# Next batch's first projections among the heads, folded shifts, a five-tile ring of turned heads and a reordered beginning

**Profile.** How to read it: one execution, slowest core, us unless ns; L and a number is a source line. 1 busy time by engine, 2 the same in 40 slices (tenths; PEclk the granted TensorE clock), 3 DMA queues, 4 the chain that set the end, 5 groups by cost and what they waited for, 6 DMA issues and landing times.

```text
span 1445.2 us, 18610 instructions
## 1 busy us (share of the span) xinstructions
PE 1364.3 (94%) x6792; PEld 1112.7 (77%) x6792; DVE 868.0 (60%) x1938; ACT 536.2 (37%) x1185; POOL 182.1 (13%) x200
## 2 busy tenths in 40 slices
PE   6889989988998779999999999999999999999997
PEld 5668867776876668888888888888888888888886
DVE  6676587487577658746547455556554546544555
ACT  2783594396278144323213123213123212212321
POOL 2222132122232125500000000000000000000000
PEclk9999999999999979999999999999999999999999
DMA  7714641860571044300011100010300101210100
GB/s 263 185 49 128 214 111 45 246 162 30 159 234 32 1 153 126 90 27 32 14 59 60 44 0 28 17 59 6 98 1 1 37 18 49 66 37 1 37 8 29
DMA packets 50987, 106.75 MB, mean 74 GB/s; under 512 B 6048, under 2 KB 11936, under 8 KB 49232
## 3 DMA queue, kind: packets, MB, share of 16 engines
q1 hardware_dynamic: 50896, 105.56, 24.3%
HBM read 73.99 MB, written 31.56 MB: 73 GB/s over the span
## 4 chain that ended last, share of the span: by engine, by line
PE 62%; DVE 1%; ACT 0%; DMA 0%; issue 0%; SPq 0%; POOLq 0%; POOL 0%; DVEq 0%
PE ring L1271 24%; PE acc L1342 24%; PE ring L1331 12%; PE ring L1295 1%; PE ring L1318 1%; PE acc L1388 1%; PE acc L1361 0%; DMA stage<-in_Wsu 0%; PE ring L1413 0%; DVE stats L1542 0%; DVE stage L1538 0%; DVE h_lo L1483 0%; DVE g_lo L1502 0%; DVE h L1496 0%; SPq L1127 0%
## 5 line engine op out<-in xcount | busy, mean ns | idle before, releaser
L1244 ACT ACTIVATE ring<-ring,b_sw 128x512 f32<-128x512 f32 x128 | 84.7, 662 | 375.7 <-PE ring L1331 375.7
L1496 DVE TENSOR_TENSOR h<-h,ring 128x512 f32<-128x512 f32 x128 | 87.5, 684 | 207.5 <-ACT ring L1244 207.4
L1271 PE MATMUL ring<-x_parts_hi,w_up_hi 128*128 128x512 f32 x512 | 201.5, 394 | 1.6 <-DVE w_up_lo L1454 1.0
L1271 PE MATMUL ring<-x_parts_lo,w_up_hi 128*128 128x512 f32 x512 | 199.9, 390 | 0.0
L1271 PE MATMUL ring<-x_parts_hi,w_up_lo 128*128 128x512 f32 x512 | 199.8, 390 | 0.0
L1230 ACT ACTIVATE h<-ring,b_up 128x512 f32<-128x512 f32 x128 | 88.2, 689 | 216.1 <-PE ring L1271 198.8
L475 ACT ACTIVATE a_probs<-a_probs,a_ntop 128x512 f32<-128x512 f32 (+3 forms) x256 | 140.5, 552 | 18.5 <-DVE a_ntop L811 17.7
L807 DVE CUSTOM_DVE_ANT_0 a_probs<-a_s,a_dist 128x512 f32<-128x512 f32 (+3 forms) x256 | 110.2, 486 | 45.8 <-PE a_s L662 44.6
L1482 DVE CAST h_hi<-h 128x512 fp32r<-128x512 f32 x128 | 54.4, 425 | 125.8 <-ACT h L1230 125.8
L1271 PEld LDWEIGHTS ring<-x_parts_hi,w_up_hi 128*128 128x128 f32 x512 | 96.5, 188 | 22.4 <-DVE w_up_lo L1454 1.8
L1271 PEld LDWEIGHTS ring<-x_parts_hi,w_up_lo 128*128 128x128 f32 x512 | 96.5, 189 | 20.4
(11 more groups left out here) (213 smaller groups left out, 2674.7 us busy)
## 6 DMA issues: line engine op xcount, KB each, us to landing
qk_parts<-a_nat SPq DMA_DIRECT2D x32, 512.0 KB, 3.1
a_stack_q<-qk_parts SPq DMA_DIRECT2D x48, 256.0 KB, 5.0
a_stack_k<-qk_parts SPq DMA_DIRECT2D x48, 256.0 KB, 6.5
wb<-expert_weights SPq DMA_DIRECT2D x48, 256.0 KB, 3.5
a_probs_t<-in_xt SPq DMA_DIRECT2D x4, 1024.0 KB, 5.0
a_x<-in_x SPq DMA_DIRECT2D x4, 1024.0 KB, 8.6
x_rows<-a_x SPq DMA_DIRECT2D x16, 256.0 KB, 6.2
stage<-x_rows SPq DMA_DIRECT2D x16, 256.0 KB, 4.9
```

The costliest lines, as they stand in the source:

```text
L1244: act.activation(z[:], z[:], ACT.Silu, bias=b_sw[:, sw_of(u), m:m + 1]).then_inc(s_silu, 1)
L1271: mm = pe.matmul(bank(c, (f"h{m}", u))[:], w_up[a][:, u, k, m * P:(m + 1) * P], xt[b][:, k, :], start=(k == 0 and n == 0), stop=(k == KT - ...
L1496: dve.tensor_tensor(h[:, m, :], h[:, m, :], bank(c, (f"z{m}", u))[:], ALU.mult).then_inc(s_zread, 1)
```

**Old kernel.**

| what | value |
|---|---|
| median of 3 runs | 1448.63 us (1447.74 to 1449.4) |
| the profiled execution, its own time | 1446.96 us |
| its span | 1445.2 us |
| PE busy | 1364.3 us (94%), 6792 matmuls |
| DVE busy | 868.0 us (60%) |
| ACT busy | 536.2 us (37%) |
| POOL busy | 182.1 us (13%) |
| DMA | 106.75 MB, mean 74 GB/s |

**Task.**

```python
def attn(x, Wqkv, bqkv, Wo, bo):
    qkv = x @ Wqkv + bqkv
    q, k, v = (heads(t) for t in jnp.split(qkv, 3, axis=-1))      # 16 heads of 32
    scores = jnp.einsum('bhid,bhjd->bhij', q, k) * scale
    scores = scores + alibi_causal_bias(s, NUM_HEADS)             # -(i-j)*slope[h], -inf above
    a = jax.nn.softmax(scores, axis=-1)
    out = jnp.einsum('bhij,bhjd->bhid', a, v).transpose(0, 2, 1, 3).reshape(b, s, H)
    return out @ Wo + bo

def xattn(x, ctx, Wq, bq, Wk, bk):
    query = jnp.einsum('bnc,dc->bnd', ctx, Wq) + bq
    key = jnp.einsum('bnc,dc->bnd', ctx, Wk) + bk
    attention = jax.nn.softmax(jnp.einsum('bnd,bmd->bnm', query, key), axis=-1)
    return jnp.einsum('bln,bmn->blm', x, attention)

x = layernorm(x + attn(x, ...))
x = layernorm(x + xattn(x, ctx_1024, ...))
x = layernorm(x + ffn(x, ...))
```

**Change tried.** It does these things in the attention half; the feed-forward half is not touched.

- The next batch's projections for the first four heads' queries and keys (24 matmuls) move from the tail into steps 7, 8, 11 and 12 of the heads. The next batch's transposed rows get a buffer of their own (`x_staged`) and are split by DVE and POOL at steps 4 to 7. The context gets its own buffer too (`craw`).
- The inverse row sums are spread over the rows in the bank `av`, from a buffer of their own (`inv_rows`), and copied from there before the product with the values writes the bank. That product comes after the step's turns instead of before them.
- The ring of exponentials shrinks from 4 to 3 heads; that of turned heads grows from 4 to 5 tiles.
- The custom DVE instruction scales by minus the slope and takes the minimum, so that its result is the shift itself. The multiplication that made `ntop` of `top` goes, and each of the four exponentials of a head waits for its own tile only.
- At the beginning, weights arrive by columns and rows by quarters in the order in which they are used; ACT makes some of the high parts; the splits of `w_x` and `Wo` move into the first batch's heads, onto DVE and POOL.

```diff
-    RING = 4
+    RING, TURNED = 3, 5
...
+        craw = sb("craw", [P, CT, S])
+        x_staged = sb("x_staged", [P, KT, S])
         inv_sb = sb("inv_sb", [P, S])
-        inv_wide = inv_sb[:].rearrange("p (t g d) -> p t g d", t=TT, g=G)
+        inv_rows = sb("inv_rows", [P, S])
+        inv_wide = inv_rows[:].rearrange("p (t g d) -> p t g d", t=TT, g=G)
...
-        probs_t = sb("probs_t", [P, G, SEEN])
+        probs_t = sb("probs_t", [P, TURNED, SEEN])
...
+        NEXT_AT = {7: [(0, 0), (0, 1)], 8: [(0, 2), (0, 3)], 11: [(1, 0), (1, 1)], 12: [(1, 2), (1, 3)]}
+        COPY_NEXT_AT = {st: tiles[-1][0] for st, tiles in NEXT_AT.items() if tiles[-1][1] == KT - 1}
+        SPLIT_NEXT_AT = {st + 2: w for st, w in COPY_NEXT_AT.items()}
+        SPLIT_X_AT, ADD_BIAS_AT = {4: 0, 5: 1, 6: 2, 7: 3}, {8: 0, 10: 1, 11: 2, 14: 3}
...
         @block.sync
-            sp.dma_start(wq_staged, io["w_qkv"][0]).then_inc(s_win[0], 16)
-            sp.dma_start(x_staged, io["xt"][0]).then_inc(s_xraw, 16)
+            load_columns(0, 0, P, 0)
+            for k in range(KT):
+                sp.dma_start(x_staged[:, k, :], io["xt"][0, :, k, :]).then_inc(s_xfirst[k], 16)
+                if k == 1:
+                    load_columns(1, 0, P, 1)
...
-            sp.dma_start(v[:], io["w_qkv"][1]).then_inc(s_win[1], 16)
-            sp.dma_start(wv_staged, io["w_qkv"][2]).then_inc(s_win[2], 16)
-            sp.dma_start(wx_staged, io["w_x"]).then_inc(s_win[3], 16)
-            sp.dma_start(x[:], io["Wo"].rearrange("(k p) n -> p k n", p=P)).then_inc(s_win[4], 16)
+            for w in range(2):
+                load_columns(w, P, 2 * P, 2 + w)
+            sp.dma_start(wv_staged, io["w_qkv"][2]).then_inc(s_win[4], 16)
+            sp.dma_start(x[:], io["Wo"].rearrange("(k p) n -> p k n", p=P)).then_inc(s_win[6], 16)
+            for w in range(2):
+                load_columns(w, 2 * P, H, 7 + w)
+            sp.dma_start(wx_staged, io["w_x"]).then_inc(s_win[5], 16)
...
         @block.gpsimd
+                    if i == 0 and 8 <= st < 8 + KT:
+                        k = st - 8
+                        pool.wait_ge(s_win[6], 16)
+                        pool.tensor_copy(w_o[0][:, k, :], x[:, k, :]).then_inc(s_wox, 1)
+                        pool.wait_ge(s_wox, k + 1)
+                        pool.tensor_tensor(w_o[1][:, k, :], x[:, k, :], w_o[0][:, k, :].bitcast(F32),
+                                           ALU.subtract).then_inc(s_wosplit, 1)
+                    if not last and st in SPLIT_NEXT_AT:
+                        low_qk(i + 1, 0, SPLIT_NEXT_AT[st])
+                    if not last and st in SPLIT_X_AT:
+                        k = SPLIT_X_AT[st]
+                        pool.wait_ge(s_xhi, KT * (i + 1) + k + 1)
+                        pool.tensor_tensor(xt[1][:, k, :], x_staged[:, k, :], xt[0][:, k, :].bitcast(F32),
+                                           ALU.subtract).then_inc(s_xlo, 1)
...
         @block.scalar
                 def exponentials(hd):
-                    act.wait_ge(s_ntop, NH * i + hd + 1)
...
-                    for t in ORDER:
+                    for n, t in enumerate(ORDER):
+                        act.wait_ge(s_ttr, TT * (NH * i + hd) + n + 1)
                         at = probs[:, hd % RING, ROW[t]:ROW[t] + (t + 1) * P]
-                        act.activation(at, at, ACT.Exp, bias=ntop[:, hd % 2, t:t + 1], scale=slope[hd],
+                        act.activation(at, at, ACT.Exp, bias=ntop[:, hd % 2, t:t + 1], scale=-1.0,
...
+                    if st in SPREAD_AT:
+                        act.wait_ge(s_spread, NG * i + SPREAD_AT[st] + 1)
...
+                        act.activation(inv_sb[:], av[:], ACT.Copy).then_inc(s_invc, 1)
                     if st in SUMS_AT:
...
                     if st < NH:
...
-                    if st in SPREAD_AT:
-                        g = SPREAD_AT[st]
-                        act.wait_ge(s_a, slots.filled(("inv", g)))
-                        act.activation(inv_sb[:], slots.bank(("inv", g))[:], ACT.Copy).then_inc(s_invc, 1)
...
                 if not last:
-                    split_x(i + 1)
-                    copy_qk(i + 1, 0, 0, slots, ("next", "q", 0))
+                    copy_qk(i + 1, 1, 0, slots, ("next", "q", 1))
                 high("at", crosst)
                 if not last:
-                    for w, g in NEXT_QK[1:]:
-                        copy_qk(i + 1, g, w, slots, ("next", "qk"[w], g))
+                    copy_qk(i + 1, 1, 1, slots, ("next", "k", 1))
...
         @block.tensor
-                    if st in USE_AT:
-                        g = USE_AT[st]
...
                     if LAG <= st < NH + LAG:
                         turn_probs(st - LAG, 0)
                         turn_probs(st - LAG, 1)
                     if LAG <= st < NH + LAG:
                         turn_probs(st - LAG, 2)
+                    if st in USE_AT:
+                        g = USE_AT[st]
+                        pe.wait_ge(s_pt0, NH * i + G * g + G)
+                        pe.wait_ge(s_pt1, 2 * (NH * i + G * g + G))
+                        pe.wait_ge(s_invc, NG * i + g + 1)
...
+                        for c in range(TT):
+                            for hh in range(G):
+                                mm = pe.matmul(av[D * hh:D * (hh + 1), c * P:S],
+                                               v[:, c, (G * g + hh) * D:(G * g + hh + 1) * D],
+                                               probs_t[:, (NH * i + G * g + hh) % TURNED, COL[c]:COL[c] + S - c * P],
+                                               start=(c == 0), stop=(c == TT - 1), skip_group_check=True)
+                        mm.then_inc(s_av, 1)
...
+                    if not last and st in NEXT_AT:
+                        for w, k in NEXT_AT[st]:
+                            if w == 0:
+                                pe.wait_ge(s_xlo, KT * (i + 1) + k + 1)
+                            project_qk_tile(slots, ("next", "qk"[w], 0), w, 0, k)
...
                 if not last:
-                    project_next_qk(i + 1, slots, NEXT_QK[:1])
+                    project_next_qk(i + 1, slots, NEXT_QK[2:3])
                 pe.wait_ge(s_px, TT * i + TT)
                 turn("at", lambda t, n: cross(t)[:, n * P:(n + 1) * P])
                 if not last:
-                    project_next_qk(i + 1, slots, NEXT_QK[1:])
+                    project_next_qk(i + 1, slots, NEXT_QK[3:])
...
             project_next_qk(0, slots, NEXT_QK)
-            pe.wait_ge(s_wq, 4)
-            project_v(slots, range(TT))
-            pe.wait_ge(s_prep, 3)
             pe.wait_ge(s_vb, 1)
...
             mm.then_inc(s_vwo, 1)
-            pe.wait_ge(s_wq, 7)
+            pe.wait_ge(s_wv, KT)
+            project_v(slots, range(TT))
+            pe.wait_ge(s_prep, 3)
...
         @block.vector
                             dve.tensor_tensor_reduce(probs[:, hd % RING, ROW[t]:ROW[t] + (t + 1) * P],
-                                                     scores[t], dist[:, S - (t + 1) * P:S], 1.0, -3e38,
-                                                     ALU.add, ALU.max, top[:, hd % 2, t:t + 1]).then_inc(s_ttr, 1)
-                        dve.wait_ge(s_ttr, TT * (NH * i + hd + 1))
-                        dve.tensor_scalar(ntop[:, hd % 2, :], top[:, hd % 2, :], -slope[hd], None,
-                                          ALU.mult).then_inc(s_ntop, 1)
+                                                     scores[t], dist[:, S - (t + 1) * P:S], -slope[hd], 3e38,
+                                                     ALU.add, ALU.min, ntop[:, hd % 2, t:t + 1]).then_inc(s_ttr, 1)
+                    if i == 0 and st == 1:
...
...
+                    if not last and st in SPLIT_X_AT:
+                        k = SPLIT_X_AT[st]
...
+                        dve.tensor_copy(xt[0][:, k, :], x_staged[:, k, :]).then_inc(s_xhi, 1)
...
                 for t in range(TT):
                     add("wo", t, s_wo)
-                    if t == 1 and not last:
-                        split_x(i + 1)
```

More of the change, by code:

```diff
@@ L135, in fillings @@
                     keys.append(("qk"[w], g))
+                if not last and st in COPY_NEXT_AT:
+                    keys.append(("next", "qk"[COPY_NEXT_AT[st]], 0))
                 if st in XQK_AT:
                     keys.append(("x", XQK_AT[st]))
-                if st in SPREAD_AT:
-                    keys.append(("inv", SPREAD_AT[st]))
             keys += [("wo", t) for t in range(TT)]
-            keys += [] if last else [("next", w, g) for g in range(2) for w in "qk"]
+            keys += [] if last else [("next", w, 1) for w in "qk"]
             keys += [("xm", t) for t in range(TT)]
@@ L148, in attention, with in_order @@
         NEXT_QK = [(w, g) for g in range(2) for w in range(2)]
+        QK_TILE, STORED = {}, {}
+        def in_order(e, g):
+            for w in range(2):
+                STORED[e, g, w] = sum(1 for b, h, u in QK_TILE if u == w and h < NG)
```

(105 more changed lines are left out.)

124 lines of the change are left out of this document (77 added, 47 removed).

**After the run.** Faster: a run takes 2.2% less time than it did.

The changed kernel takes 1415.67 us (median, 1414.7 to 1418.67) beside 1449.02 us of the kernel before in the same comparison: 33.4 us less, ratio 0.9777 with the 95% interval 0.9762 to 0.9793. The time lies inside the range of the forecast, 8 us under its likeliest value.

The account below looks back on a forecast made before the run. PE was taken to set the attention half's pace, yet idle 10.4 us of about 120 us per batch, nearly all in the heads. Gains of 16 + 3 + 6 = 25 us gave 1424 us, range 1412 to 1438 us.

Parts of the forecast that it names:

- The step on the tail: Tails of three batches: 24 matmuls of 0.225 us, 5.4 us, leave each and go into the heads' idle time.
- a tail that has fewer projections to cover the first normalization: Tails of three batches: 1 us a batch taken off the gain, as fewer projections remain to cover the first normalization.
- The step on the room in the heads: Heads: with most shift waits gone, PE's 10.4 us idle per batch should hold the extra matmuls without growing.
- The term that was mis-sized: Waits in the heads: 1 us gone per batch in three batches, perhaps 3 us in the last.
- The beginning: Start to first head: 7 us gained, less 1 us for splits that now run in the first heads: 6 us.
- an earlier first matmul by small transfers: Beginning: with rows by quarters and weights by columns, the first matmul can start some 4 us earlier.
- The strongest way to the other side: Heads: ACT's wait for the spread and DVE's row splits add 9 us a batch, near 1453 us; slower overall: 0.03.
- The forecast sum: Whole kernel: 16 us from three batches, 3 from the last, 6 from the beginning, 25 us less, so 1424 us.

**Why the prediction was right, and where its sum was short.**

The main cause of the 33.4 us is twofold, and the two halves are nearly equal. With the next batch's 24 matmuls put back into the tail alone the kernel took 1428.69 us, 13.0 us more than the changed kernel's 1415.67. With the maximum turned into the shift by a multiplication of its own again, and one wait for all four exponentials of a head, it took 1431.2 us, 15.5 us more. With both put back it took 1446.09 us, 30.4 us more, almost the time before. The rest is the beginning, 6.4 us by the first score matmul (41.0 to 34.6 us), the product with the values placed after the turns with its ring of five (10.0 us more when put back; 4.9 us if all heads had lost what those at full granted clock lost), less what other parts of the change cost.

The step on the tail was right. It said that 24 matmuls of 0.225 us, 5.4 us, leave each of three tails. The tails fell from 49.5 to 44.1 us. It then took off 1 us a batch for a tail that has fewer projections to cover the first normalization. That cost does not exist: PE is busy 43.76 of the 44.10 us of such a tail and shows no wait for the first normalization there, and a tail with the matmuls back is 49.4 us long, 5.3 us more. This term was too careful by 3 us.

The step on the room in the heads was right in its size and wrong in its reason. It said that the heads' 10.4 us of idle PE time would take in the 5.4 us once the waits for the shifts were gone. They do take them in: the moved work costs 1.3 us a batch (heads of 68.2 us with, 66.9 us without). But the waits need not go first. Without the folded shift, where the heads have 11.4 us of idle PE time before the matmuls come in instead of 7.1, the moved matmuls cost 0.4 us (72.2 against 71.8 us).

The term that was mis-sized is that of the waits, 1 us a batch and 3 us in the last, 6 us in all. The folded shift alone is worth 4.0 us a batch and 3.1 us in the last, 15.0 us in the span. The prediction took the 17.7 us of ACT's idle time before the exponentials as the whole of it, spread it over 64 heads at 0.28 us each, and expected a large part of it to be covered by others. It lay in 12 heads, 6.6 us of it in the very first, and the removed multiplication cost more than this wait: with the shift put back the wait grew by 12.1 us and the heads by 15.0 us. In the heads ACT is busy 60.3 of 68.2 us and DVE 48.8, and PE, DVE and ACT hand each head on to one another; that a delay of any of them therefore goes through is an argument, not a measurement.

Two things in the removed step can be read from the trace. One is the wait for four tiles: in the first head of each batch ACT stood idle 1.76 us, behind a multiplication of only 0.17 us, against 0.52 us in the changed kernel; 1.03 us of it passed between the end of the first tile's custom instruction and that of the fourth's. The other was overlooked in the rows of the kernel before, where 12 of 64 multiplications took 0.70 to 0.96 us: a 128x4 multiplication that takes 0.17 us at its shortest lasted up to 1.00 us when it began while POOL ran, and ACT stood idle up to 1.61 us behind it. With the shift put back these multiplications take 20.3 us over 64 heads, 9.4 us more than at 0.17 us each. The long runs alone are not the cause: the last batch had two of them (1.00 and 0.73 us) and its heads still grew by 3.1 us. How the 15 us divide between the multiplication and the one wait, no run told apart.

The heads' net gain is smaller, 1.7 to 2.0 us in a batch with the matmuls and 3.8 us in the last, 9.3 us in all where the prediction had 6. So its figure for the heads came close partly by luck: a gain that was put at least 9 us too low (the product behind the turns, counted in the same term, adds to the 15.0 us) was offset by costs that it put at nothing. These are the 1.3 us a batch of the matmuls and what the rest of the change brings: with both main parts put back, the third batch's heads were 1.6 us longer than those of before (71.8 against 70.2 us). The last batch's, which split no rows for a next batch but have the spread in the product's bank and the shorter ring of exponentials, were 0.7 us shorter (69.4 against 70.1). That points to the row splits, but the first batch's, with the splits, were only 0.6 us longer (70.6 against 70.0), and no run isolated them.

The Trainium skill, page "SBUF — State Buffer", section "SBUF: two separate sides", says that DVE and GpSimd share one pair of SBUF ports as an exclusive lock, which a DVE instruction of certain kinds and a GpSimd instruction each hold for their whole length. The trace agrees: with the shift put back, all 18 long multiplications began while POOL ran and ended 0.02 to 0.03 us after its instruction. The custom instruction that now makes the shift reads the scores from PSUM and was not held up: its 64 runs in the third batch's heads took 0.28 to 0.69 us by their four widths, and the 14 runs of 512 columns that in all heads lay wholly within an instruction of POOL took 0.69 us like the other 50. The mean over all heads is 486 ns in the kernel before and in the changed one, where POOL does more.

The beginning was forecast as 7 us less 1 us for splits that now run in the first heads. It brought 6.4 us, and the first batch's heads are as long as the others' (68.3 and 68.2 us), so the deferred splits cost nothing there. The forecast named two causes and gave the first, an earlier first matmul by small transfers, 4 us. PE's first wait did fall by 3.4 us (10.4 to 7.0), but with whole transfers put back the kernel took 1417.34 us, only 1.7 us more. The splits and the order of work are left with the larger share, 4.5 us, which was not taken apart.

The strongest way to the other side, that ACT, waiting in order for the spread before its exponentials, would make the heads 9 us longer, did not come: ACT shows no wait for the spread in the changed kernel, and its waits before the exponentials fell to 3.5 us. Its 1453 us did not follow from its own terms either: three times 3.6 us, with the gains of the beginning and the last batch eaten, is near 1460 us; 1453 keeps the beginning's 6 us.

The forecast sum was 25 us against 33.4 measured. By the measured stretches of the span it is 6.4 (beginning) + 16.2 (tails) + 9.3 (heads) = 31.9 us, where the prediction had 6, 13 and 6 once its 16 is divided into three tails of 5.4 - 1 us and three times 1 us of waits.

**What to carry to other kernels.**

Look up not only how long a small instruction takes in the mean, but its shortest and longest run, who is idle behind it, and how much must be finished before it can start: a 128x4 multiplication between two engines that are busy 72% (DVE) and 88% (ACT) of a stretch, with the wait for four tiles that hung on it, cost 15.5 us, more than the 13.0 us that 24 full matmuls a batch brought by their move. Fold such a step into the instruction that makes its input when that one has a free factor, and let each consumer wait for its own tile. Here work moved out of a full stretch gave its full length back there, 5.3 of 5.4 us, and cost a quarter of it in a stretch of 66.9 us with 7.1 us of idle PE time.

**What the runs showed of the hardware that was not expected.**

A small SBUF-to-SBUF instruction of DVE that began while POOL ran lasted until POOL's instruction had ended, up to 1.35 us instead of 0.17 in the kernel with matmuls and shift put back, and the custom instruction that reads PSUM did not. The mean of the small one rose from 0.29 us in the third batch's heads of the kernel before to 0.43 us in that kernel, with more POOL work beside it.

Pauses of PE in the heads were followed by the lower clock in one kernel and not in another. With the product ahead of the turns, PE waited 2.4 us for DVE's copy of a turned head and then 1.1 us for POOL, in the first batch; its windows around it (PE busy, granted clock, DMA):

```profile
94.00:98.00 4.00, 1.61 (x15) 1.00 0.61 108
98.00:102.00 4.00, 2.86 (x15) 0.60 1.03 247
102.00:106.00 4.00, 4.00 (x15) 0.54 0.17 38
106.00:110.00 4.00, 4.00 (x39) 1.00 0.00 0
```

A granted clock near 0.5 is the lower of the two levels, 1.2 of 2.4 GHz. In the changed kernel the same place has a pause too, with waits of 1.3 and 1.0 us (1.95 us busy of 4), and the clock stays full:

```profile
94.00:98.00 4.00, 1.95 (x15) 1.00 0.84 194
98.00:102.00 4.00, 4.00 (x33) 1.00 0.88 192
```

The difference is small and its price is not: with order and ring put back, the two batches with a lowered clock lost 4.5 and 3.1 us in their heads, the one at full clock 1.3 us. Which property of a pause brings the lower clock, these runs do not show.
